# A column scan on TensorE whose loop runs all 31 pairs of steps, with no pair written out ahead

## The edit

TensorE's function for two steps loses its flag for the first pair. The written-out call is gone, and the loop counts from 0 instead of 1. The wait for the first 12 pieces of `w_lo` stands ahead of the loop; the wait for all 16 stands inside the body, in the first step of each pair, at the first product that takes the last group of tiles.

```diff
-            def two_steps(first):
+            def two_steps():
 
                 for b in range(2):
                     waited = set()
...
                         if j not in waited:
 
                             pe.wait_ge(parts_ready[j], 1)
-                            if first and b == 0:
-                                pe.wait_ge(w_lo_done, 2 * GROUPS[j].stop)
+                            if b == 0 and GROUPS[j].stop == CT:
+                                pe.wait_ge(w_lo_done, 2 * CT)
...
-            two_steps(True)
-            with nc.Fori(1, STEPS // 2, engines=[mybir.EngineType.PE]):
-                two_steps(False)
+            pe.wait_ge(w_lo_done, 2 * GROUPS[1].stop)
+            with nc.Fori(0, STEPS // 2, engines=[mybir.EngineType.PE]):
+                two_steps()
```

## What the kernel has to compute

```python
Wc = conv_w[:, :, 0, 4]

def step(prev, x_i):
    y = jnp.einsum('oc,nch->noh', Wc, prev) + conv_b[None, :, None]
    y = jnp.where(y >= 0, y, prelu_a * y)
    cur = y + x_i
    return (cur, cur)
x = jnp.moveaxis(feature, 3, 0)
_, fwd_rest = jax.lax.scan(step, x[0], x[1:])
fl = jnp.concatenate([x[0:1], fwd_rest], axis=0)
_, bwd_rest = jax.lax.scan(step, fl[-1], fl[:-1], reverse=True)
```

## Where the time went without the edit

| what | value |
|---|---|
| time, median of 3 (lowest to highest) | 296.42 us (296.4 to 296.97) |
| profiled execution, own time | 295.72 us |
| its span on the slowest core | 294.0 us |
| TensorE matmul busy | 276.3 us, 94% |
| TensorE weight load busy | 249.6 us, 85% |
| VectorE busy | 238.0 us, 81% |
| TensorE share of the chain that ended last | 80% |
| granted TensorE clock, mean of a core | 0.993 to 1.000 |

### Profiler output for the unedited kernel

The page is one execution under the profiler, slowest core; times in us unless marked ns, Lnnn a source line. Parts: engine busy times, 40 slices in busy tenths (PEclk is TensorE's granted clock), DMA queues, the critical chain, the costliest instruction groups (busy, mean ns, idle before and its releaser), DMA issues.

```text
span 294.0 us, 19245 instructions; the slowest of 8 cores (292.2 to 294.0 us)
## 1 busy us (share of the span) xinstructions
PE 276.3 (94%) x8531; PEld 249.6 (85%) x8531; DVE 238.0 (81%) x1348; ACT 80.1 (27%) x208; POOL 35.5 (12%) x108
## 2 busy tenths in 40 slices
PE   4866898989999999999999999999999999999996
PEld 4753343436999999999999999999999999999996
DVE  1776689986778888888888888888888888888886
ACT  4874964556633222000001000111111111111110
POOL 8664100002000000000000000111111111111110
PEclk9999999999999999999999999999999999999999
DMA  7969600000000000000000000000000000000001
GB/s 168 291 205 258 235 0 3 0 0 4 2 4 0 1 0 0 1 0 0 1 0 0 0 1 0 0 36 1 36 0 37 0 36 1 36 0 36 1 36 36
DMA packets 5252, 10.78 MB, mean 37 GB/s; under 512 B 1112, under 2 KB 1264, under 8 KB 5232
## 3 DMA queue, kind: packets, MB, share of 16 engines
q1 hardware_dynamic: 5232, 10.56, 11.8%
HBM read 8.46 MB, written 2.10 MB: 36 GB/s over the span
## 4 chain that ended last, share of the span: by engine, by line
PE 80%; DVE 7%; DMA 6%; SPq 3%; issue 2%; ACT 1%; DVEq 0%; ACTq 0%
PE ps_out L754 37%; PE ps_out L759 33%; DMA w_raw<-w_t 3%; DMA other_sb<-x_other 3%; PE ps_out L747 2%; PE ps_out L629 2%; SPq L318 1%; DVE below_flags L1072 1%; DVE w_hi L974 1%; PE ps_values L629 1%; SPq L319 1%; PE ps_out L744 1%; DVE y L1180 1%; PE ps_values L683 1%; PE ps_spare L618 1%
## 5 line engine op out<-in xcount | busy, mean ns | idle before, releaser
L759 PE MATMUL ps_out<-now,w_lo 128*128 128x48 bf16 x3968 | 215.0, 183 | 0.6 <-issue 0.6
L754 PE MATMUL ps_out<-now,w_hi 128*128 128x48 bf16 x3968 | 214.9, 183 | 0.5 <-issue 0.4
L754 PEld LDWEIGHTS ps_out<-now,w_hi 128*128 128x128 f16 x3968 | 209.3, 96 | 2.1 <-issue 0.8
L759 PEld LDWEIGHTS ps_out<-now,w_lo 128*128 128x128 f16 x3968 | 208.5, 96 | 0.7 <-issue 0.7
L1180 DVE TENSOR_REDUCE y<-ps_out 128x16 f32<-128x48 f32 x310 | 72.3, 235 | 29.7 <-PE ps_out L759 29.7
L1164 DVE TENSOR_TENSOR now<-now 128x48 f32<-128x48 f32 (+1 forms) x370 | 73.0, 198 | 4.7 <-DVE now L1164 0.5
L1189 DVE SCALAR_TENSOR_TENSOR bent<-y,slope 128x48 f32<-128x48 f32 x186 | 48.9, 263 | 2.3
L1212 DVE SCALAR_TENSOR_TENSOR now<-bent,w_unit,state 128x48 f32<-128x48 f32 x183 | 48.1, 263 | 0.2 <-issue 0.2
L602 ACT ACTIVATE out_sb<-now,state_scale 128x128 f32<-128x128 f32 x31 | 12.5, 402 | 97.0 <-DVE now L1212 97.0
L486 POOL TENSOR_TENSOR out_sb<-out_sb,x_sb 128x128 f32<-128x128 f32 x31 | 14.2, 458 | 158.2 <-ACT out_sb L602 158.2
L600 ACT ACTIVATE state<-now 128x128 f32<-128x128 f32 x30 | 9.3, 310 | 84.9 <-DVE now L1212 84.9
(11 more groups left out here) (218 smaller groups left out, 201.1 us busy)
## 6 DMA issues: line engine op xcount, KB each, us to landing
w_raw<-w_t SPq DMA_DIRECT2D x8, 512.0 KB, 10.9
x_sb<-x_own SPq DMA_DIRECT2D x8, 256.0 KB, 6.7
other_sb<-x_other SPq DMA_DIRECT2D x8, 256.0 KB, 6.7
out_cols<-out_sb SPq DMA_DIRECT2D x7, 256.0 KB, 2.0
out_cols<-out_sb SPq DMA_DIRECT2D x1, 192.0 KB, 1.9
params<-gates SPq DMA_DIRECT2D x1, 60.0 KB, 2.4
bias_rows<-conv_bias SPq DMA_DIRECT2D x3, 4.0 KB
out_cols<-out_sb SPq DMA_DIRECT2D x1, 48.0 KB, 1.5
```

The source lines that it names most:

```text
L754: first = pe.matmul(out_tile(q, o), w_hi[:, k, lanes], parts, start=begins and k == GROUPS[j].start, stop=False)
L759: last = pe.matmul(out_tile(q, o), w_lo[:, k, lanes], parts, start=False, stop=ends and k == GROUPS[j].stop - 1)
```

## Expected

TensorE was taken to set the time from the scan's start: 296.42 us, less 1.25 for late code, plus 0.2 for the added wait, gives 295.4 us, within 294.8 to 296.4 in 8 of 10 cases.

## Measured

Change in run time: -0.85%.

The changed kernel took 294.09 us (median of 4 runs, 293.59 to 294.93) beside 296.69 us (4 runs of the kernel before, 296.4 to 296.97): ratio 0.9915, 95% interval 0.9888 to 0.9942. In a second series on the chip (12 runs beside 17) it was 294.27 beside 296.05 us: ratio 0.9944, 0.9923 to 0.9965.

The account below looks back on a forecast made before the run.

Parts of the forecast that it names:

- TensorE's progress sets the end of the scan: Scan: TensorE is busy through all of a 7.06 us middle pair, so delaying or sparing it moves the end equally.
- The code of a second copy arrives late: Loop's first pass behind the written pair: new code arrives too late, holding TensorE twice, for 0.37 and 0.58 us.
- no code at all is loaded later: Instructions are still loaded by DMA around the loop's first pass and no longer later; no separate size given.
- the term for late code: Loop's first pass, 8.31 us: with one copy of the code it loses its 1.25 us over a later pass.
- the added wait was put down as a cost: Wait on the weights' remainders in each of 31 passes: 0.2 us in the sum, 0.3 us at most.
- 10 ns per wait: Added wait in the loop's body: behind a late wait it may cost some 10 ns, an estimate, over 31 passes.
- the 40 ns of its rival: Added wait in each pass: opens a gap of about 40 ns, 1.2 us over 31 passes; slower given 0.09.
- the shortest at 3.39 us: Written pair's step with all these waits: shortest at 3.39 us, so a wait already met seems nearly free.
- The rival: Holds stay in any loop's first pass and the added wait costs 1.2 us: 297.6 us; slower given 0.09.

## Afterwards

### Why the prediction was right in direction and wrong in size

The forecast was 295.4 us against 296.42, from 1.25 us less for code that arrives late and 0.2 us more for the added wait. Measured were 294.09 us beside 296.69 in the first series, below the range of 294.8 to 296.4 that was given, and 294.27 beside 296.05 in the second. The main cause is in the scan, which became 1.55 us shorter (216.23 to 214.68 us, mean of the cores): 0.87 us because TensorE's code is no longer late, and 0.68 us because the added wait shortens every pair of steps.

- **TensorE's progress sets the end of the scan.** This held. What each kernel saved or lost in the scan beside the kernel before came out in its time, as the ratio of the times gives it. With the wait alone added the scan changed by -0.9 us and the time by -1.0 us; with the first pair in the loop and the wait moved away from the wait for tiles, by -0.7 and -0.7; with such a wait beside all six waits of a pair, by -3.6 and -3.3; with two pairs written out, by +0.7 and +1.0; the changed kernel in its second series, by -1.6 and -1.7.
- **The code of a second copy arrives late.** The mechanism was right. With one pair written out 6 pieces of code moved on one queue, with none 4, with two pairs 8, and the first three pairs took 0.91, 0.04 and 1.54 us more than middle ones. In the kernel before, the 18 gaps of 0.185 us or more between the starts of products in these pairs (eight cores) each ended 1.29 to 1.55 us after such a piece had landed. With two pairs written out, the second of them held although it stands in no loop. The Trainium skill, "Advanced Engine Details and Errata", section "ISA Cache", gives cache lines of 16 KB, 256 instructions each, and 128 KB for TensorE. The trace agrees on the piece: 16 KB each, and two pieces per copy of a pair, which has 266 products with a weight load each. In the kernel before none came on that queue after 100 us, so the loop's later passes ran on code that was there. The prediction's reading that no code at all is loaded later was too wide: a second queue of code moved 7 of its 14 pieces after 100 us, but it moves 14 in every kernel.
- **The size of the term for late code, 1.25 us, was one core's.** It was read from the slowest core, whose holds were among the longest; over the eight cores the first three pairs cost 0.40 to 1.17 us over middle ones, 0.91 on the mean, and the change took 0.87 us of it away. The size also differs from one execution to the next: with the wait alone added and the same six pieces it was 0.66 us on the mean.
- **The step that failed: the added wait was put down as a cost, 0.2 us in the sum and 0.3 us at most.** It was a gain of 0.68 us. Standing next to the wait for the last group of tiles, it was merged with it into one wait for two semaphores, which ended 45 ns after VectorE's signal where a wait for one ended 90 ns after it. The pair fell from 7.056 to 7.033 us. With this wait alone added, and the written pair kept, the pairs took 7.033 us as well and the kernel 295.18 us beside 296.0; with the same wait one unit of products ahead, unmerged, they took 7.06 us. Neither the 10 ns per wait of the forecast nor the 40 ns of its rival had a row behind it; the unmerged wait left a pair 0 to 11 ns longer than before, and two cores of the kernel with two written pairs had those 11 ns without it. The prediction reasoned from the pair written out, whose first step, with all these waits, it read as the shortest at 3.39 us. Cut at its bias products that step took 3.47 us and the next one 3.46, so it was not shorter, and the row could not show how fast a wait ends once VectorE signals. And the prediction took TensorE, busy in all of a middle pair by the profile, for an engine that never waits. Gaps of 20 to 130 ns at the waits for tiles do not show as idle time, since each product is on record for 183 ns, but they count in the sum over 31 pairs.
- **The rival,** holds that stay in any first pass of a loop and a gap of 40 ns that the wait opens, 297.6 us together, did not happen in either part.
- **The two misses pull against each other.** The forecast took off 1.05 us in all; the scan lost 1.55. The late code gave 0.38 us less than forecast and the wait 0.88 us more.
- **What is left over.** The first series fell by 2.6 us, the scan by 1.55. In 12 more runs the changed kernel was 0.56% below the kernel before (0.35 to 0.77%), which is about 1.7 us of 296.05. In the profile of the kernel before the scan starts at 70.0 to 71.1 us, in that of the changed one at 68.7 to 72.0, depending on the core: this stretch scatters by more than the effect, and a median of 4 runs carries some of that scatter. The mean over the cores is 70.5 us before and 70.4 and 69.9 us in two traces of the changed kernel; nothing in them shows the change acting there, and an effect of a few tenths is not ruled out. So how far below the range the first series fell is, as far as the traces show, in part chance.

What was not settled is why a wait for two semaphores ends sooner. Only its record, which begins before the signal, and its end were seen.

### What to carry to other kernels

Read a pair of steps product by product before costing a wait in it: an engine at full busy time can still lose tens of nanoseconds at each hand-over, and over 31 passes those can be worth nearly as much as the stalls at the start (0.68 beside 0.87 us here). Code written out ahead of a loop is paid for in code that must arrive; where an engine runs through new code as fast as TensorE does here, put the first pass inside the loop. Shortening one hand-over of several pays only until the next signal of the other engine sets the pace: six merged waits gave 0.066 us per pair beyond the one, not the 0.18 that had been expected from adding up what each wait gains.

### What the runs showed of the hardware

A wait of TensorE for one semaphore is recorded as 51 ns and ended 90 to 91 ns after VectorE's signal (medians) in every kernel that has such waits for tiles. A wait for two, of which one was met long before, is on record while it still waits (352 ns in the median in the changed kernel, 395 ns in the kernel with six such waits in a pair) and ended 44 to 46 ns after the signal (medians). By the Trainium skill, "Perfetto Trace Analysis", section "Sequencer-only Instruction (DRAIN, etc)", a sequencer instruction's record starts when all its semaphores are satisfied. The single waits fit that, starting 39 to 40 ns after the signal; the merged ones of the changed kernel start some 300 ns before it, and here the measurement decides.

A new piece of TensorE's code, where it came late, left TensorE idle for 0.18 to 0.58 us in the rows looked at, and TensorE went on 1.2 to 1.6 us after the piece had landed. Between cores that run the same program side by side, the first three pairs of the kernel before cost from 0.40 to 1.17 us over middle ones.
